# Attention with the exponentials as the stationary operand, 256-row query tiles and three score slots

## What was changed

A step is now 256 queries against 256 keys of both heads: still 128x1024 exponentials and 1024 steps. Scores are four matmuls of 256 columns where they were two of 512. Each 128x128 square of exponentials is loaded as weights, and 64 value columns and a column of ones stream past it: eight matmuls of 65 columns a step, all into bank 6, where queries lie on the partitions. The sums come out as the 65th column, so the separate ones matmuls go. The results of a tile of 256 queries are divided by their sums on VectorE (a reciprocal of 128x4), turned back by two transposes through bank 7, and copied to HDS. Scores have three slots (banks 0 to 5), units one bank (7) in place of two. TensorE goes in 512 cycles of two steps, each step's scores issued by themselves; a projection unit puts four matmuls of 512 columns in each of two cycles.

```diff
 def pair_units(p):
+    units = [((8 * t + 1, TURN), "t", 8 * p + t - 1, [(8 * t + 1, 1)])
+             for t in range(8) if 8 * p + t >= 1]
...
+    names = [("q", i) for i in range(4)] + [("k", i) for i in range(8)]
     if p < 6:
-        return q + [x for i in range(8) for x in (("k", i, 8), ("v", i, 8))] + sg
+        names += [("v", i) for i in range(8)]
+    firsts = [8 * t + r for t in range(8) for r in ((1, 3, 5) if t < 4 else (1, 3))]
+    for (kind, i), first in zip(names, firsts):
+        units.append(((first, UNIT), kind, i, [(first, 4), (first + 1, 4)]))
+    for i, cycle in enumerate(SAMPLE_CYCLES):
+        units.append(((cycle, SCORES), "s", i, [(cycle, 1)]))
...
-    sb("VA0", [128, 32, 256], BF16, kf + 81920)
+    sb("VA0", [128, 32, 260], BF16, kf + 81920)
...
+def turn_pe(nc, E):
+    ps = E["PS"][:, 7, 0:128].bitcast(BF16)
+    for b in range(2):
+        mm = nc.tensor.transpose(ps[:, 128 * b:128 * b + 128], E["CPB"][:, b, :], E["identb"][:])
+    return mm
...
     def scores(g):
...
-        if g >= 2:
-            TE.wait_ge(S["exp"], g - 1)
-        both_heads(TE, PS, b, K, 128 * j, Q, 512 * t).then_inc(S["qk"], 1)
+        for d in range(2):
+            k = 256 * j + 128 * d
+            for a in range(2):
+                mm = TE.matmul(PS[:, b + a, 256 * d:256 * d + 256], K[64 * a:64 * a + 64, k:k + 128],
+                               Q[64 * a:64 * a + 64, 256 * t:256 * t + 256], start=True, stop=True,
+                               tile_position=(64 * a, 0))
+        mm.then_inc(S["qk"], 1)
 
     def weighted(g):
...
-        TE.wait_ge(S["exp"], g + 2)
...
         for d in range(2):
-            for c in range(4):
-                o = 128 * (p % 2) + 32 * c
-                mm = TE.matmul(PS[32 * c:32 * c + 32, 4, :], V[:, j + d, o:o + 32],
-                               E["PT"][:, (g + d) % NPT, 512 * (c // 2):512 * (c // 2) + 512],
-                               start=(j + d == 0), stop=(j + d == 31),
-                               tile_position=(0, 32 * c))
-        for c in range(4):
-            a, d = divmod(c, 2)
-            mm = TE.matmul(PS[32 * c:32 * c + 32, 5, :], E["onesb"][:, 0:32],
-                           E["PT"][:, (g + d) % NPT, 512 * a:512 * a + 512],
-                           start=(j == 0), stop=(j == 30), tile_position=(0, 32 * c))
-        mm.then_inc(S["pv"], 2)
+            for a in range(2):
+                v = 130 * (p % 2) + 64 * a
+                for b in range(2):
+                    o = 512 * a + 256 * d + 128 * b
+                    i = 2 * a + b
+                    mm = TE.matmul(PS[:, 6, 65 * i:65 * i + 65], E["PT"][:, g % NPT, o:o + 128],
+                                   V[:, 2 * j + d, v:v + 65], start=(j + d + i == 0),
+                                   stop=(j + d + i == 19))
+        mm.then_inc(S["pv"], 1)
...
-    for g in range(1024):
...
+    for c in range(512):
+        p, cycle = divmod(c, 64)
+        if c >= 1:
+            TE.wait_ge(S["exp"], 2 * c - 1)
+        scores(2 * c + 1)
+        unit_pe(nc, E, S, p, cycle, SCORES)
+        unit_pe(nc, E, S, p, cycle, TURN)
+        if c >= 1:
+            weighted(2 * c - 2)
+            TE.wait_ge(S["exp"], 2 * c)
+            weighted(2 * c - 1)
+        if c < 511:
+            scores(2 * c + 2)
+        unit_pe(nc, E, S, p, cycle, UNIT)
...
-                      PS[:, 2 * (g % 2):2 * (g % 2) + 2, :].rearrange("p a q -> p (a q)"),
+                      PS[:, 2 * (g % 3):2 * (g % 3) + 2, :].rearrange("p a q -> p (a q)"),
...
+    def scaled(tile):
+        VE.wait_ge(S["pv"], 16 * (tile + 1))
+        VE.drain()
+        VE.reciprocal(E["RZ"].rearrange("p (a b) -> p a b", b=2),
+                      PS[:, 6, 64:196].rearrange("p (a e) -> p a e", e=66)[:, :, 0:66:65])
+        VE.drain()
+        for a in range(2):
+            mm = VE.tensor_tensor(
+                out=E["CPB"][:, :, 64 * a:64 * a + 64],
+                in0=PS[:, 6, 131 * a:131 * a + 130].rearrange("p (b e) -> p b e", e=65)[:, :, 0:64],
+                in1=E["RZ"][:, 2 * a:2 * a + 2].unsqueeze(2).to_broadcast([128, 2, 64]),
+                op=ALU.mult)
+        mm.then_inc(S["cp"], 1)
```

More of the change, by code:

```diff
@@ L30 @@
 SAMPLE_AT = (22, 23, 25, 27, 29, 30)
+SAMPLE_CYCLES = (23, 24, 31, 32, 37, 38, 39, 40, 45, 46, 47, 48, 53, 54, 55, 56)
+SCORES, TURN, UNIT = 0, 1, 2
 def pair_units(p):
-    q = [("q", s, 8) for s in range(4)]
-    sg = [("s", i, 3 if i < 7 else 6) for i in range(8)] + [("g", 0, 3), ("g", 1, 3)]
-    if p < 6:
-        return q + [x for i in range(8) for x in (("k", i, 8), ("v", i, 8))] + sg
-    if p == 6:
-        return q + [("k", i, 8) for i in range(8)] + sg
-    return [("f", 0, 16), ("f", 1, 16), ("w", 0, 20)] + [("o", i, 9) for i in range(8)]
@@ L44 @@
-UNITS = [pair_units(_p) for _p in range(8)]
[L45 to L61, removed]
@@ new lines, in pair_units @@
+    if p == 7:
+        for i, first in ((0, 3), (1, 10)):
+            units.append(((first, UNIT), "f", i, [(first + c, 4) for c in range(4)]))
+        for i in range(8):
+            first = 25 + 8 * (i // 2) + 4 * (i % 2)
+            units.append(((first, UNIT), "o", i, [(first + c, 3) for c in range(3)]))
+        return sorted(units)
+    names = [("q", i) for i in range(4)] + [("k", i) for i in range(8)]
+    if p < 6:
+        names += [("v", i) for i in range(8)]
+    firsts = [8 * t + r for t in range(8) for r in ((1, 3, 5) if t < 4 else (1, 3))]
@@ new lines, in pair_units @@
+    for (kind, i), first in zip(names, firsts):
+        units.append(((first, UNIT), kind, i, [(first, 4), (first + 1, 4)]))
+    for i, cycle in enumerate(SAMPLE_CYCLES):
+        units.append(((cycle, SCORES), "s", i, [(cycle, 1)]))
+    for i in range(2):
+        units.append(((61 + i, UNIT), "g", i, [(61 + i, 1)]))
+    return sorted(units)
+UNITS = [pair_units(_p) for _p in range(8)]
+UNO = [sum(len(UNITS[_x]) for _x in range(_p)) for _p in range(9)]
+UTOT = UNO[8]
+KEYS_IN = [UNO[_p] + max(_k for _k, _u in enumerate(UNITS[_p]) if _u[1] == "k") + 1
+           for _p in range(7)]
@@ L85, in blk, with turned, pieces @@
+def turned(tile):
+    if tile == 63:
+        return UTOT + 1
+    p = (tile + 1) // 8
+    return UNO[p] + [_u[1:3] for _u in UNITS[p]].index(("t", tile)) + 1
+def pieces(p, cycle, phase):
+    for k, (first, kind, i, cycles) in enumerate(UNITS[p]):
+        if first[1] == phase:
+            done = 0
+            for c, n in cycles:
+                if c == cycle:
+                    yield UNO[p] + k, kind, i, done, n, (c, n) == cycles[-1]
+                done += n
 def blk(n):
@@ L152, in memory @@
     sb("PT", [128, NPT, 1024], BF16, kf + 114688)
-    sb("VA1", [128, 32, 256], BF16, kf + 128768)
+    sb("VA1", [128, 32, 260], BF16, kf + 128768)
     sb("KP1", [128, 4096], BF16, kf + 145408)
     sb("QP1", [128, 2048], BF16, kf + 153600)
-    sb("CP", [128, 512], F32, kf + 157696)
-    sb("RL", [128, 512], F32, kf + 159744)
-    sb("RZ", [128, 512], F32, kf + 124928)
+    sb("CPB", [128, 2, 128], BF16, kf + 157696)
+    sb("RZ", [128, 4], F32, kf + 159744)
     sb("LR", [128, 2, 512], BF16, kf + 161792)
@@ L320, in proj_pool @@
             else:
-                GP.wait_ge(S["free"], UNO[n][0])
+                GP.wait_ge(S["free"], KEYS_IN[n - 1])
             load_kq(GP, E, S, n + 2)
@@ L434, in guard_pe, with value_columns, ones_columns @@
     return TE.matmul(E["PS"][:, bank, 0:32], E["ones32"][:], E["DG"][:], start=True, stop=True)
+def value_columns(E, m, c):
+    return E[f"VA{m % 2}"][:, c:c + 2, :].rearrange("p c (h e) -> p (c h) e", e=65)[:, :, 0:64]
+def ones_columns(E, m):
+    return E[f"VA{m % 2}"].rearrange("p c (h e) -> p (c h) e", e=130)[:, :, 64]
 def proj_act(nc, E, S):
@@ L468, in values @@
         AC.wait_ge(S["v0"], n + 1)
-        AC.activation(E["VA0"][:, 2 * n:2 * n + 2, :].rearrange("p c e -> p (c e)"),
-                      PS[:, 4 + n % 2, :], AF.Copy).then_inc(S["v0e"], 1)
+        AC.activation(value_columns(E, 0, 2 * n), PS[:, 4 + n % 2, :].rearrange(
+            "p (c e) -> p c e", e=64), AF.Copy).then_inc(S["v0e"], 1)
     def item(r, i):
@@ L525, in proj_dve @@
     VE.memset(E["CMP"][:], 0.0)
+    VE.memset(ones_columns(E, 0), 1.0)
     def queries(s):
@@ L606, in guard_dve, with unit_pe @@
     return VE.tensor_copy(E["NEGG"][:, 4 * n:4 * n + 4], PS[:, bank, 4 * n:4 * n + 4])
-def unit_bank(E, u):
-    return E["PS"][:, 6 + u % 2, :]
-def unit_pe(nc, E, S, p):
+def unit_pe(nc, E, S, p, cycle, phase):
     TE = nc.tensor
     n = p + 1
[L623 to L633, removed]
+    ps = E["PS"][:, 7, :]
+    for u, kind, i, x, quanta, last in pieces(p, cycle, phase):
+        if kind == "t":
+            TE.wait_ge(S["cp"], i + 1)
+        if kind == "g":
+            TE.wait_ge(S["ng"], 3 * n + 1 + i)
+        if (kind, i, x) == ("q", 0, 0):
+            TE.wait_ge(S["wkq"][n % 2], 16 * ((n + 1) // 2))
+        if (kind, i, x) == ("v", 0, 0) and p % 2 == 0:
```

(183 more changed lines are left out.)

## The computation

```python
def attn(x, w_qkv, b_qkv, w_o, b_o):            # x: layer norm of [4, 4096, 1024]
    qkv = einsum('bld,ed->ble', x, w_qkv) + b_qkv
    q, k, v = split(qkv, 3)                     # 16 heads of 64
    attn = softmax(einsum('blhc,bmhc->bhlm', q, k) / 32)
    heads = einsum('bhlm,bmhc->blhc', attn, v)
    return einsum('bld,ed->ble', heads, w_o) + b_o + x
x = x + attn(layernorm(x))
x = x + ffn(layernorm(x))    # router, top 2 of 8 experts (hidden 2048), shared expert
```

## Where the time went without the edit

| What | Value |
| --- | --- |
| Median of 3 runs | 2576.47 us (2570.96 to 2682.65) |
| Span of the profiled execution, slowest core (the time of its own) | 2592.5 us; the 8 cores 2536.5 to 2592.5 |
| TensorE busy, share of the span | 2433.3 us, 94% |
| ScalarE busy | 1363.1 us, 53%; exponentials alone 1077.4 us |
| VectorE busy | 901.1 us, 35% |
| 125 to 1225 us: TensorE, ScalarE, VectorE busy | 1054.41, 1080.92, 463.25 of 1100.00 us |
| Granted TensorE clock in that stretch | 1.00 of full speed |
| Reciprocals of VectorE in that stretch | 64, 108.6 us |

### Profiler output for the unedited kernel

How to read it: one execution, slowest core, us unless ns; L and a number is a source line. 1 busy time by engine, 2 the same in 40 slices (tenths; PEclk the granted TensorE clock), 3 DMA queues, 4 the chain that set the end, 5 groups by cost and what they waited for, 6 DMA issues and landing times.

```text
span 2592.5 us, 47084 instructions; the slowest of 8 cores (2536.5 to 2592.5 us)
## 1 busy us (share of the span) xinstructions
PE 2433.3 (94%) x17393; PEld 1042.0 (40%) x17393; DVE 901.1 (35%) x1518; ACT 1363.1 (53%) x1452; POOL 398.0 (15%) x438
## 2 busy tenths in 40 slices
PE   4899999999999999798999999999899989999997
PEld 3533333333333332223655444444444434444443
DVE  6624344443435343445752122222222211222221
ACT  4699999999999999997331110011111111111111
POOL 0000000000000000000000000133233323333331
PEclk9999999999999999999999999999999999999999
DMA  8766676667676666796520137723942862772326
GB/s 279 132 114 115 107 122 107 115 107 123 107 115 115 107 115 115 141 203 165 203 107 21 69 125 234 219 34 50 355 84 38 256 195 37 219 231 38 37 43 214
DMA packets 74460, 344.21 MB, mean 133 GB/s; under 512 B 33648, under 2 KB 34064, under 8 KB 59696
## 3 DMA queue, kind: packets, MB, share of 16 engines
q0 software_dynamic: 51648, 264.62, 47.8%
q1 hardware_dynamic: 16352, 67.84, 8.0%
q10 hardware_dynamic: 6240, 8.72, 1.4%
HBM read 803.74 MB, written 161.48 MB: 372 GB/s over the span
## 4 chain that ended last, share of the span: by engine, by line
PE 73%; ACT 9%; issue 4%; another core or an unknown queue 4%; DVE 4%; DMA 4%; DVEq 1%; ACTq 0%; POOL 0%; POOLq 0%
PE PS L423 10%; ACT PT L771 9%; PE PS L1570 9%; PE PS L1046 8%; PE PS L726 8%; PE PS L1555 8%; PE PS L1580 8%; PE PS L633 6%; PE PS L1087 4%; PE PS L647 3%; PE PS L732 3%; DMA XBG<-x2s,TOKW 2%; PE PS L692 2%; PE PS L1549 1%
## 5 line engine op out<-in xcount | busy, mean ns | idle before, releaser
L771 ACT ACTIVATE PT<-PS,NEGG 128x1024 bf16<-128x1024 f32 x1024 | 1077.4, 1134 | 13.1 <-PE PS L423 10.6
L1627 ACT ACTIVATE SILH<-PS 128x512 bf16<-128x512 f32 x156 | 93.2, 597 | 873.7 <-PE PS L1570 802.9
L423 PE MATMUL PS<-QP,KP 64*128 64x512 bf16 x2048 | 400.2, 386 | 32.4 <-ACT PT L771 30.8
L726 PE MATMUL PS<-PT,VA 128*32 128x512 bf16 x4096 | 315.9, 385 | 0.9 <-ACT PT L771 0.9
L1555 PE MATMUL PS<-W2S,HTB 128*128 128x512 bf16 x1248 | 286.5, 383 | 19.9 <-DVE HTB L1646 15.1
L1570 PE MATMUL PS<-W13S,XBT 128*128 128x512 bf16 x1248 | 298.1, 382 | 0.0
L1580 PE MATMUL PS<-W13S,XBT 128*128 128x512 bf16 x1248 | 294.8, 379 | 0.0
L1656 DVE TENSOR_TENSOR SILH<-PS,SILH 128x512 bf16<-128x512 f32 x156 | 107.9, 692 | 486.6 <-PE PS L1580 371.2
L423 PEld LDWEIGHTS PS<-QP,KP 64*128 64x128 bf16 x2048 | 103.0, 92 | 422.0 <-issue 421.2
L1046 PE MATMUL PS<-XL2T,SW 128*128 128x512 bf16 x1024 | 222.8, 379 | 2.6 <-DVE HT L1188 2.6
L1442 POOL DMA_INDIRECT W13S<-w13b,IDX x156 | 154.5, 990 | 318.7 <-PE PS L1046 149.6
(11 more groups left out here) (162 smaller groups left out, 2009.6 us busy)
## 6 DMA issues: line engine op xcount, KB each, us to landing
w13b<-w13f POOLq DMA_DIRECT2D x64, 1024.0 KB, 9.1
w2b<-w2f POOLq DMA_DIRECT2D x32, 1024.0 KB, 9.2
XT<-x_kv SPq DMA_DIRECT2D x16, 1024.0 KB, 17.5
wsb<-wsf POOLq DMA_DIRECT2D x14, 1024.0 KB, 9.0
SW<-wsb SPq DMA_DIRECT2D x14, 1024.0 KB, 43.0
XY<-x_kv SPq DMA_DIRECT2D x16, 512.0 KB, 13.9
yscr<-XY SPq DMA_DIRECT2D x16, 512.0 KB, 4.2
x2s<-XL SPq DMA_DIRECT2D x16, 512.0 KB, 2.9
```

The lines of the kernel that those rows point to most:

```text
L423: mm = TE.matmul(PS[:, b + a, :], K[64 * a:64 * a + 64, k:k + 128], Q[64 * a:64 * a + 64, q:q + 512], start=True, stop=True, tile_position ...
L726: mm = TE.matmul(PS[32 * c:32 * c + 32, 4, :], V[:, j + d, o:o + 32], E["PT"][:, (g + d) % NPT, 512 * (c // 2):512 * (c // 2) + 512], star ...
L771: AC.activation(E["PT"][:, g % NPT, :], PS[:, 2 * (g % 2):2 * (g % 2) + 2, :].rearrange("p a q -> p (a q)"), AF.Exp, bias=E["NEGG"][:, P:P ...
```

## Expected

The prediction took ScalarE and TensorE as nearly balanced in the attention stage. Full pairs (795 us) and lighter pairs (259) gave 1054 us, 34 less than before; with 3 us added for handoffs it forecast 2545 us, range 2515 to 2630.

## Timing with the edit

New time over old: 1.0114, so slower.

The kernel became slower: the ratio to the kernel before is 1.0114, with a 95% interval from 1.0088 to 1.0140 (medians of 20 runs each: 2620.89 and 2590.06 us; disturbed runs are in the medians and not in the ratio). 1.14% of 2590 us is about 30 us. It was forecast to be 31 us faster.

What follows compares the result with a forecast made beforehand.

Steps and rivals of the forecast that it cites:

- The price of a short matmul: Attention stage, TensorE: each 65-column matmul with its own weights was taken at 41 ns, between 27 and 55 ns.
- The strongest way to the other side: Weights load no faster than in transposes: 55 ns a matmul, stage 1142 us, kernel 2630; slower by over 2% given 18%.
- a full pair: Attention stage, six full head pairs: four tiles at 17.0 us and four at 16.1, 132.5 us each, 795 together.
- the lighter pairs: Attention stage, the two head pairs with less unit work: 259 us together.
- I add 3 us for handoffs at tiles: Attention stage, handoffs at tiles: 3 us added to the summed time.
- The sum over the cycles: Attention stage: cycles of 1.30 us, or 2.37 with units, against 2.02 of ScalarE, summed over head pairs to 1054 us.
- those with four or fewer fit: Attention stage: eight cycles with four or fewer of units stay within ScalarE's 16.1 us; those with six need 17.0.
- VectorE is off the path: Attention stage: VectorE loses the wide reciprocals and was said not to limit the time; no size of its own.
- The stages behind keep their lengths: Stages after attention: they start earlier and take as long as before.
- ScalarE's own pace: Attention stage: 1.01 us an exponential, 1034 us for all 1024, against a stage of 1088 us.

## Afterwards

### Why the prediction was wrong

The prediction said 2545 us from 2576 (31 us faster), in a range of 2515 to 2630. The measured ratio of 1.0114, put on 2576 us, is about 2606 us: inside the range, but on the other side of the kernel before.

**The main cause** of the slowdown is that TensorE runs out of instructions. The attention stage, from the first exponential to the end of the last, grew by 38.6 us in the mean of the 8 cores (1090.3 to 1128.9). A step's values take eight short matmuls in place of an average of six long ones and its scores four in place of two, each with a load of weights: 4224 matmuls more. While 96 copies of expert weights run beside it, TensorE stops for up to 4 us at places where it waits for no engine, 21.6 us a core against 0.4 before, and behind a stall its clock was at 0.50 for some microseconds (sixteen short matmuls in 1.00 us, not 0.59). With the copies moved behind the stage the stalls were 0.7 us and the stage 1097.3 us instead of 1128.9: 31.6 us. The stage of the kernel before, with its copies moved the same way, gained 1.4 us. So 30.2 of the 38.6 us by which the stage grew come from the copies and the dense stream together; neither alone makes them.

That the missing thing is the instructions themselves shows in the trace. On the six cores with complete records all 69 stalls stand at the same place in a block of 256 of TensorE's records, and each of the 96 stalls of the eight cores ends 2.2 to 3.4 us after a packet of 16384 bytes of the instruction queue has started. A block lasted 12.9 us before the change and 9.5 after, and its packet started 7.7 and 5.1 us ahead of use in the median (8.0 with the copies moved away). "Runtime: NRT & Kernel Launch" of the Trainium skill, section "Instruction fetch mechanics", says that an engine's instructions are refilled in 16 KiB blocks of 256 over a DMA queue of its own while it runs, and that crossing a block is mostly hidden. The trace agrees on the size of a packet and on the 256. "Mostly hidden" agrees with the kernel before (0.4 us of stalls a core) and with the run with late copies (0.7 us), and not with the kernel as changed; there the measurement decides. The prediction has no term for this: it priced the short matmuls by their time alone.

**The price of a short matmul** was put at 41 ns, the middle between 27 and 55. It was lower than that: sixteen take 0.59 us with one change of shape of about 0.1 us, so about 31 ns each, weight load included, as an estimate. A cycle of two steps with a projection unit took 2.22 us, not 2.37. The strongest way to the other side that the prediction named, 55 ns a matmul and 2630 us, did not happen; the kernel became slower by another way. Its sum was off too: by the prediction's own cycles a full pair at 55 ns is 4 x 18.8 + 4 x 16.6 = 142 us and not 147, and with the lighter pairs as it had them the kernel takes about 2600 us.

**"I add 3 us for handoffs at tiles"** is a mis-sized term. With one bank for the values and one for the units, TensorE goes on only when VectorE has emptied them: it stood idle on VectorE for 48 to 51 us a core in the stage, against 8 to 11 before. Not all of it reaches the end. ScalarE's timeline of the kernel after shows where it does, by gaps in front of the exponentials:

```profile
449.81 16.89 ACT L770 ACTIVATE PT<-PS,NEGG 128x1024 bf16<-128x1024 f32 x16 [0.93 <-PE PS L716]
467.63 12.74 ACT L770 ACTIVATE PT<-PS,NEGG 128x1024 bf16<-128x1024 f32 x12 [0.93 <-PE PS L716]
```

From start to start these sixteen exponentials, one tile, took 17.82 us, where ScalarE alone needs 16.0 (in the last pair of the kernel before, 128 exponentials took 128.2 us).

The sum over the cycles also left out the guard's samples, 16 matmuls of 512 columns a pair, 0.31 us each from start to start (466.18 to 466.49), with a wait for bank 7 in front of some (0.75 us there). The tiles show it. With the copies moved behind the stage, the eight tiles of a full pair took 16.6, 16.5, 17.6, 17.8, 17.4, 17.1, 17.1 and 16.5 us (medians over cores and pairs 1 to 6). The prediction had 17.0 for the first four and 16.1 for the others, as "those with four or fewer fit". The first two have six cycles with units, no sample and no wait on VectorE, and beat their 17.0; the next five have two or four samples and 0.7 to 1.3 us of such waits each. How much of their excess is the samples' own time and how much the waits was not measured apart: with the samples behind the value products, the waits moved in front of the turning transposes.

That is why a full pair takes 137.5 us even with no stalls, and not the 132.5 that was summed. The forecast gain of 6 x (137.8 - 132.5) = 32 us in the six full pairs was lost there.

**"VectorE is off the path"** failed in the last pair. The prediction gave the two lighter pairs, the seventh and eighth, 259 us together; they took 285.5 (135.5 + 150.0), and 271.6 with the copies moved behind the stage. In the last pair VectorE also makes the row statistics of the output projection, in a chain of up to 5 us, and its program has them ahead of the division that TensorE now waits for. TensorE stood idle on VectorE for 12 us a core in that pair, and not at all before. Issuing one unit in two a cycle earlier gave 6.1 us back there, both with the copies in the stage (150.0 to 143.9) and with them behind it (138.8 to 132.7). Before, VectorE copied the two accumulator banks out first (0.69 and 0.68 us) and did the rest of the division behind.

**"The stages behind keep their lengths"** was nearly right, and off in the kernel's favour. From the last exponential to the shared expert's first matmul core 7 needed 89.5 us before and 83.8 after: the division of the last tile was a chain of copies, sums, two reciprocals and a product from 1212.91 to 1221.27 us, and is now three short instructions of about 1 us in all. In the mean of the 8 cores this part fell from 91.3 to 83.8 us, so of the 38.6 us of the stage 31 are left, about what the ratio says. The routed experts add nothing in the mean: from their first matmul to the end 896.7 us before and 896.9 after, though single cores range from 874 to 938 with the same code.

**What held.** ScalarE's own pace, 1.00 to 1.01 us an exponential, stayed the floor, and TensorE's work set the pace of the kernel before. With the copies behind the stage, the output-projection unit one cycle earlier and the guard's samples behind the value products, the changed stage was 1086.1 us, 3 us better than that of the kernel before with late copies (1088.9). So in that test the idea breaks about even in the stage; what it adds around it costs the time. The test is no remedy: with the copies that late, the routed experts wait for them, and the whole kernel took 3230 us.

### What to carry to other kernels

A change that trades few long matmuls for many short ones has to be priced by instructions too: ask how many microseconds a block of 256 instructions lasts (12.9 here before, 9.5 after), and what DMA traffic runs beside. Where two single-buffered banks stand between TensorE and VectorE, follow VectorE's program in order through every tile, the oddest one above all, since everything ahead of the emptying instruction is now on the path. A saved matmul brought nothing here where a handoff that waited as long came behind it. And a sum over cycles has to have every kind of matmul in it, the small ones between the units too.

### What the runs showed of the hardware

- A 128x65 bf16 matmul with its own 128x128 weights went at about 31 ns in a run of sixteen (estimated above), against 55 ns for a 128x128 transpose (four in 0.22 us in the kernel before). "TensorE: Matmul & The Clock Gate" of the Trainium skill, section "Back-to-back issue gap", has about 81 ns for 128 columns in a stream of loads and matmuls; here, in a run of four, it was 55 ns, and the measurement decides.
- A change between the shapes of tiles (64x128 for scores, 128x128 for the rest) costs about 0.1 us, an estimate: three unit matmuls stood 0.76 us ahead of the next group in the kernel before and four 0.97 us after, so one is 0.21 us and 0.13 us are left.
- In the changed kernel all 69 stalls of over 0.7 us on the six cores with complete records stood at one place in 256 of TensorE's records, and TensorE went on 2.2 us or more after the start of the instruction queue's packet of 16384 bytes, which itself took about 1 us.
- The granted clock of TensorE fell without stalls too. From 1085 to 1205 us it was 1.00 in the kernel before, 0.88 on core 7 and 0.90 on core 1 after, and still 0.97 on core 7 and 0.94 on core 1 with the copies moved behind the stage, where core 1 has no stall in the stage. In this stretch TensorE was busy for 113.4 us before, and for 95.6, 96.8, 103.1 and 101.0 in the other four. What that costs by itself was not measured.

```profile
1085.00:1205.00 120.00, 113.44 (x1060) 32.22 (x1058) 50.85 (x72) 119.95 (x120) 3.44 (x7) 1.00 0.92 184
```

```profile
1085.00:1205.00 120.00, 95.59 (x1306) 53.70 (x1303) 22.96 (x51) 103.83 (x103) 3.93 (x8) 0.88 0.90 182
```

```profile
1085.00:1205.00 120.00, 103.05 (x1462) 54.90 (x1459) 29.25 (x71) 114.23 (x114) 0.51 (x1) 0.97 0.33 112
```

These are the busy times of that stretch on core 7 before, after and with late copies. The columns are the length in us, the busy time and number of instructions of TensorE, weight loads, VectorE, ScalarE and GpSimd, the granted clock, the DMA share and GB/s. With the copies gone, 114 exponentials fall into it instead of 103.
